# A two-layer macaron block on 8 cores: last weight rows subtracted on GpSimd, fp4 weights in three parts, the value bias inside the gelu, one reciprocal per head group, and a new step order

## The diff under test

The last row of Wk, Wq and Wv is loaded over 127 partitions, and POOL subtracts it in place; the bias row is loaded straight into its place. The twelve matmuls and three copies that did this are gone. The fp4 weights become three parts, gate, up and down, with semaphores of their own and on two DMA queues; POOL takes the end of the quantising of up and down, and the splitting of the bias rows becomes a step of its own. The value bias of the last attention is no longer a matmul ahead of each of 16 value products: the gelu adds it, once per group of heads. The sums of a head group are inverted by one instruction instead of two, and the product is made in two halves. The costs, the priorities and 21 priorities of single steps are new, so the order of steps on every engine is another one.

```diff
-    "weights": [("dve", 7.2), ("pool", 0.1), ("pe", 1.28), ("act", 0.7)], "less_row": [("pe", 3), ("act", 0.72)],
-    "x_stats": [("dve", 0.9), ("pool", 1.15)], "x_norm": [("act", 0.8)],
+    "weights": [("dve", 3.9), ("pe", 0.64), ("act", 0.46)], "bias_parts": [("pool", 2.9)],
+    "less_row": [("pool", 2.16)], "x_stats": [("dve", 0.9), ("pool", 1.15)], "x_norm": [("act", 0.8)],
     "x_quant": [("dve", 1.8), ("act", 0.4), ("pool", 2.15)], "x_turn": [("pe", 0.22), ("act", 0.26)],
...
-READY = {"weights": 7.0, "x_stats": 4.0}
+READY = {("weights", 0): 4.5, ("weights", 1): 5.5, ("weights", 2): 8.0, "x_stats": 3.6, "less_row": 17.0, "bias_parts": 18.0}
...
+SINGLE = {
+    ('x_quant', 0): 100, ('down', 3): -3, ('e_v', 14): -8, ('g', 5): 300, ('max', 1, 2, 1, 0): -8,
+    ('out_norm', 5): 8, ('x_quant', 3): -120, ('g', 13): 8, ('d_add', 4): -3, ('values', 25): -3,
+    ('n_norm', 11): 300, ('hidden', 0): -8, ('out_add', 7): 3, ('ff0', 0): -50, ('scores', 13): 50,
+    ('h_turn', 22): 8, ('n_turn', 14): -20, ('row_max', 0, 2): 50, ('values', 39): -20, ('d_hidden', 5): 8,
+    ('max', 0, 1, 0, 0): -120,
 }
...
-        WR = [slice(0, 6 * D), slice(6 * D, WR_N)]
+        WR = [slice(0, 3 * D), slice(3 * D, 6 * D), slice(6 * D, WR_N)]
...
+        last_rows = V[0].rearrange("p t h d -> p (t h d)")
+        cs = carver(V_END, V_END + HD)
+        last_rows = [last_rows[:, 0:HD], last_rows[:, HD:2 * HD], cs([HD])]
...
-            add(("weights", 0), banks=2)
-            add(("weights", 1), banks=1, parts=[("dve", 2.4), ("pool", 4.0), ("pe", 0.4), ("act", 0.5)])
+            add(("weights", 0), banks=1)
+            add(("weights", 1), banks=1, parts=[("dve", 2.3), ("pool", 3.1), ("pe", 0.8), ("act", 0.46)])
+            add(("weights", 2), banks=1, parts=[("dve", 2.1), ("pool", 2.9), ("pe", 0.4), ("act", 0.65)])
+            add(("bias_parts",))
             for p in range(GROUPS):
                 fp4(p)
                 if p < 3:
-                    add(("less_row", p), ("gate_up", 2 * p + 1), banks=2)
...
+        def load_weights(queue, k, name):
+
+
+            at = 3 * D * k
+            queue.dma_start(wr[:, at:at + 2 * D].rearrange("p (j n) -> p j n", j=2),
+                            A[name][0:256, :].rearrange("(j p) n -> p j n", p=P)).then_inc(s_ldwr[k], 16)
+            queue.dma_start(wr[0:96, at + 2 * D:at + 3 * D], A[name][256:GI, :]).then_inc(s_ldwr[k], 16)
+
...
+                    load_weights(sp, 1, "L0_ffn_w_up")
...
-            for k, (t, name) in enumerate(((Wk, "Wk"), (Wq, "Wq"), (Wv, "Wv"))):
-                sp.dma_start(t, A["L0_attn_" + name]).then_inc(s_ldw[k], 16)
-            sp.wait_ge(s_zero, 4)
-            for k, name in enumerate(("bk", "bq")):
-                sp.dma_start(brow[k][1:2, :], A["L0_attn_" + name].rearrange("(o n) -> o n", o=1)
-                             ).then_inc(s_ldr[k], 16)
-            sp.dma_start(brow[2][1:2, :].rearrange("o (a p) -> o a p", p=P),
-                         A["L0_attn_bv"].rearrange("p (o a) -> o a p", o=1),
-                         allow_slow_non_contiguous=True).then_inc(s_ldr[2], 16)
+            for k, (t, name) in enumerate(((Wk, "k"), (Wq, "q"), (Wv, "v"))):
+                sp.dma_start(t[0:D - 1, :], A["L0_attn_W" + name][0:D - 1, :]).then_inc(s_ldw[k], 16)
+                if name == "v":
+                    sp.dma_start(t[D - 1:D, :].rearrange("o (a p) -> o a p", p=P),
+                                 A["L0_attn_bv"].rearrange("p (o a) -> o a p", o=1),
+                                 allow_slow_non_contiguous=True).then_inc(s_ldw[k], 16)
+                else:
+                    sp.dma_start(t[D - 1:D, :], A["L0_attn_b" + name].rearrange("(o n) -> o n", o=1)
+                                 ).then_inc(s_ldw[k], 16)
+                sp.wait_ge(s_zero, k + 1)
+                sp.dma_start(last_rows[k][0:D - 1, :], A["L0_attn_W" + name][D - 1, :].partition_broadcast(D - 1)
+                             ).then_inc(s_ldw[k], 16)
             for name, at, n in (("L0_attn_bo", BIAS_O, D), ("L0_attn_b2", BIAS_2, D), ("L1_ffn_b2", BIAS_F2, D),
-                                ("L1_attn_bf", BIAS_F, D), ("L1_attn_bv", BIAS_V, FF)):
+                                ("L1_attn_bf", BIAS_F, D)):
                 sp.dma_start(wrow[at // P:(at + n) // P, :], A[name].rearrange("(a n) -> a n", n=P)
...
+            for k, last in enumerate((-1.0, -1.0, 0.0)):
+                v.memset(last_rows[k][96:P, :], last).then_inc(s_zero, 1)
...
+                if k:
+                    w = wr[:, WR[k]]
+                    to_fp4(w, wm[:, WR[k]], ws[:, 0, WR[k].start // BLK:WR[k].stop // BLK], w.shape[1] // BLK, s_wR, k, s_wq2)
...
+            def bias_parts():
...
+            def less_row(k):
+
+
+                pool.wait_ge(s_ldw[k], 16 * 3)
+                w = (Wk, Wq, Wv)[k]
+                for n in range(2):
+                    c = slice(512 * n, 512 * n + 512)
+                    last = v.tensor_tensor(w[:, c], w[:, c], last_rows[k][:, c], ALU.subtract)
+                last.then_inc(s_lrc, 1)
...
-            for k, name in enumerate(("L0_ffn_w_gate", "L0_ffn_w_up")):
-                if k == 0:
-                    act.wait_ge(s_set, 1)
-                act.dma_start(wr[:, 3 * D * k:3 * D * k + 2 * D].rearrange("p (j n) -> p j n", j=2),
-                              A[name][0:256, :].rearrange("(j p) n -> p j n", p=P)).then_inc(s_ld["wr"], 16)
-                act.dma_start(wr[0:96, 3 * D * k + 2 * D:3 * D * k + 3 * D], A[name][256:GI, :]
-                              ).then_inc(s_ld["wr"], 16)
-            act.dma_start(wr[:, 6 * D:6 * D + GI], A["L0_ffn_w_down"]).then_inc(s_ld["wr"], 16)
+            load_weights(act, 0, "L0_ffn_w_gate")
+            act.dma_start(wr[:, WR[2]], A["L0_ffn_w_down"]).then_inc(s_ldwr[2], 16)
...
-            def less_row(k):
-
-
-                act.wait_ge(s_lr, k + 1)
-                v.copy((Wk, Wq, Wv)[k], bank(bank_of["less_row", k], 2)).then_inc(s_lrc, 1)
...
+                for g in range(HGROUPS):
+                    o = GT[:, g, P * hf:P * hf + P]
+                    act.wait_ge(s_on, HGROUPS * hf + g + 1)
+                    v.activation(o, o, ACT.Gelu, bias=ebv[:, g:g + 1]).then_inc(s_og, 1)
...
-                dve.wait_ge(s_ld["wr"], 16 * 5)
+                dve.wait_ge(s_ldwr[k], 16 if k == 2 else 16 * 2)
...
+                me.wait(me.did(v.reciprocal(DN[k % 2], o[:, P:2 * P])))
                 for a in range(2):
                     r, other = slice(64 * a, 64 * a + 64), slice(64 - 64 * a, 128 - 64 * a)
-                    n = me.did(v.reciprocal(DN[k % 2][r, :], o[other, P:2 * P]))
-                me.wait(n)
-                v.tensor_tensor(GT[:, g, P * hf:P * hf + P], o[:, 0:P], DN[k % 2], ALU.mult).then_inc(s_on, 1)
+                    last = v.tensor_tensor(GT[r, g, P * hf:P * hf + P], o[r, 0:P], DN[k % 2][other, :], ALU.mult)
+                last.then_inc(s_on, 1)
...
-            def less_row(k):
-
-
-                b, t = bank_of["less_row", k], (Wk, Wq, Wv)[k]
-                pe.wait_ge(s_ldw[k], 16)
-                pe.wait_ge(s_ldr[k], 16)
-                pe.wait_ge(s_less, 2)
-                if k < 2:
-                    pe.wait_ge(s_one, k + 1)
-                for n in range(2):
-                    B[b + n].free(pe)
-                for n in range(2):
-                    c = slice(512 * n, 512 * n + 512)
-                    mm(bank(b + n), less, t[:, c], start=True, stop=False, skip_group_check=True)
-                    last = mm(bank(b + n), to_last, brow[k][:, c], start=False, stop=True, skip_group_check=True)
-                last.then_inc(s_lr, 1)
-                for n in range(2):
-                    B[b + n].read_by((s_lrc, k + 1))
 
             def turn(step, m, x, tiles, ready, turned, copied):
...
-                bias(o, BIAS_V, FF)
-                mm(o, xeT[:, P * (t % 2):P * (t % 2) + P], eWv[:, :], start=False, stop=True, skip_group_check=True
-                   ).then_inc(s_v, 1)
+                mm(o, xeT[:, P * (t % 2):P * (t % 2) + P], eWv[:, :], start=True, stop=True).then_inc(s_v, 1)
...
-                pe.wait_ge(s_og, j + 1)
                 b.free(pe)
                 bias(o[:, 0:P], BIAS_F, D)
                 for k in range(HGROUPS):
+                    pe.wait_ge(s_og, HGROUPS * j + k + 1)
                     last = mm(o[:, 0:P], GT[:, k, P * j:P * j + P], eWf[:, k, :], start=False,
```

More of the change, by code:

```diff
@@ L65 @@
 PICK, TRI, DIAG, EYE, MASK_END = 0, 2 * P, 2 * P + TPC * OWN, 3 * P + TPC * OWN, 3 * P + TPC * OWN + OWN
-BIAS_O, BIAS_2, BIAS_F2, BIAS_F, BIAS_V, BIAS_END = 0, 128, 256, 384, 512, 1024
+BIAS_O, BIAS_2, BIAS_F2, BIAS_F, BIAS_END = 0, 128, 256, 384, 512
 RINGS = (4, 8)
@@ L95 @@
     "turn_max": [("pe", 0.11), ("act", 0.18), ("sp", 0.1), ("hwdge", 1.2), ("maxima", 2)], "scores": [],
-    "values": [], "norm": [("dve", 2.1)], "gelu": [("act", 0.66)], "wf": [("pe", 1)],
```

(99 more changed lines are left out.)

18 lines of the change are left out of this document (5 added, 13 removed).

## What the kernel has to compute

```
x = src                                        # 1 x 2048 x 128, float32
x = x + 0.5 * L0_ffn(layernorm(x))             # fp4: down(silu(gate(x)) * up(x)), inner size 352
x = x + L0_attn(layernorm(x))                  # linear attention, 16 heads of 64, then a feed-forward of 512
x = x + 0.5 * L0_ffn(layernorm(x))
x = x + 0.5 * L1_ffn(layernorm(x))             # relu, 512 wide
x = x + L1_attn(layernorm(x))                  # causal softmax over 2048 rows, 16 heads
x = x + 0.5 * L1_ffn(layernorm(x))

fp4_linear(x, w):  xq, wq = quantise(x), quantise(w)   # blocks of 16, the grid 0 .. 6 times the block's scale
                   return xq @ wq.T
L0_attn:  q, k, v = src @ Wq + bq, src @ Wk + bk, src @ Wv + bv;  Q, K = elu(q) + 1, elu(k) + 1
          o = (Q @ (K.T @ v)) / (Q @ sum(K));  x1 = norm(src + o @ Wo + bo)
          return norm(x1 + gelu(x1 @ W1 + b1) @ W2 + b2)
L1_attn:  K = x @ Wk + bk;  V = x @ Wv + bv;  o = softmax(heads(x) @ K.T + causal) @ V
          return x + gelu(o) @ Wf + bf
```

## Baseline

| | before |
|---|---|
| time, median of 2 runs | 506.52 us (505.97 to 507.07) |
| the profiled execution's own time | 508.04 us |
| span of its slowest core, core 5 | 506.3 us (the eight: 497.6 to 506.3) |
| PE busy | 419.8 us, 83% of the span |
| DVE busy | 334.0 us, 66% |
| ACT busy | 271.1 us, 54% |
| POOL busy | 263.4 us, 52% |
| moved by DMA | 13.72 MB |
| mean granted TensorE clock, core 5 | 0.951 |

### One profiled run, no edit

How to read it: one execution, slowest core, us unless ns; L and a number is a source line. 1 busy time by engine, 2 the same in 40 slices (tenths; PEclk the granted TensorE clock), 3 DMA queues, 4 the chain that set the end, 5 groups by cost and what they waited for, 6 DMA issues and landing times.

```text
span 506.3 us, 10832 instructions; the slowest of 8 cores (497.6 to 506.3 us)
## 1 busy us (share of the span) xinstructions
PE 419.8 (83%) x3991; PEld 300.0 (59%) x3991; DVE 334.0 (66%) x822; ACT 271.1 (54%) x571; POOL 263.4 (52%) x504
## 2 busy tenths in 40 slices
PE   0167899999999999799999989998977776688875
PEld 0123365555537787788877968676654354466764
DVE  4955578787436646679998859764644848967231
ACT  1124367666553358288666695776754343574522
POOL 7275656664400024637957887989881744111220
PEclk9999789999999999899999999999998887889986
DMA  7545000000000000000000010041055142000000
GB/s 202 143 66 122 1 1 0 2 0 1 1 0 1 2 0 1 2 0 3 1 0 3 22 20 1 3 83 13 8 107 96 20 103 30 3 3 4 5 3 10
DMA packets 19983, 13.72 MB, mean 27 GB/s; under 512 B 6410, under 2 KB 19034, under 8 KB 19932
## 3 DMA queue, kind: packets, MB, share of 16 engines
q1 hardware_dynamic: 19020, 12.50, 12.0%
q10 hardware_dynamic: 912, 0.54, 0.4%
HBM read 10.78 MB, written 2.10 MB: 25 GB/s over the span
## 4 chain that ended last, share of the span: by engine, by line
PE 45%; DVE 20%; POOL 12%; ACT 8%; issue 7%; DMA 5%; SPq 2%; ACTq 0%; POOLq 0%; DVEq 0%
PE psum L1734 4%; PE psum L1667 4%; PE psum L1617 4%; PE psum L1819 4%; DVE arena L1506 4%; PE psum L1683 4%; PE psum L1990 4%; DMA arena<-scr_key_parts 3%; PE psum L1643 2%; POOL rs L820 2%; DVE arena L1421 2%; DMA arena<-in_L_ffn_w_down_dram 2%; PE psum L1804 2%; PE psum L1849 2%; ACT arena L1225 2%
## 5 line engine op out<-in xcount | busy, mean ns | idle before, releaser
L820 POOL TENSOR_TENSOR rs<-ve,mhalf 128x2 f32<-128x2 f32 (+1 forms) x58 | 40.1, 692 | 72.5 <-DVE ve L1319 72.5
L1506 DVE TENSOR_REDUCE arena<-psum 128x2 f32<-128x1024 f32 x40 | 46.6, 1218 | 14.3 <-PE psum L1934 10.0
L1225 ACT ACTIVATE arena<-psum 128x1024 f32<-128x1024 f32 (+1 forms) x40 | 33.4, 900 | 35.5 <-PE psum L1967 35.4
L947 POOL TENSOR_SCALAR_AFFINE_SELECT arena<-arena 16x32 f32<-16x32 f32 x128 | 21.6, 203 | 56.6 <-ACT arena L1225 56.6
L830 POOL TENSOR_TENSOR hv<-hv,hm 128x704 f32<-128x704 f32 x16 | 27.2, 1700 | 44.0 <-ACT hm L997 44.0
L1617 PE MATMUL psum<-WguT,xqT 128*128 128x352 f32 x128 | 42.8, 477 | 1.9 <-ACT xqT L1020 1.7
L1990 PE MATMUL psum<-arena,ones 128*32 128x128 f32 (+7 forms) x768 | 39.6, 256 | 2.9 <-issue 2.8
L1990 PE MATMUL psum<-arena 128*32 128x128 f32 (+7 forms) x768 | 39.7, 255 | 1.5 <-issue 1.0
L1990 PEld LDWEIGHTS psum<-arena 128*32 128x32 f32 x768 | 34.6, 116 | 6.3 <-issue 5.3
L1990 PEld LDWEIGHTS psum<-arena,ones 128*32 128x32 f32 x768 | 33.5, 116 | 3.9 <-issue 3.8
L1617 PEld LDWEIGHTS psum<-WguT,xqT 128*128 128x128 f32 x128 | 24.1, 197 | 15.3 <-issue 3.3
(11 more groups left out here) (194 smaller groups left out, 1102.7 us busy)
## 6 DMA issues: line engine op xcount, KB each, us to landing
scr_key_parts<-arena SPq DMA_DIRECT2D x8, 192.0 KB, 2.8
arena<-scr_key_parts SPq DMA_DIRECT2D x8, 192.0 KB
arena<-in_c_key_rows_dram SPq DMA_DIRECT2D x8, 128.0 KB
arena<-scr_key_parts SPq DMA_DIRECT2D x8, 128.0 KB
X<-in_L_attn_src_dram SPq DMA_DIRECT2D x3, 256.0 KB, 8.9
arena<-in_L_attn_Wk_dram SPq DMA_DIRECT2D x1, 512.0 KB, 13.5
arena<-in_L_attn_Wq_dram SPq DMA_DIRECT2D x1, 512.0 KB, 12.5
arena<-in_L_attn_Wv_dram SPq DMA_DIRECT2D x1, 512.0 KB, 12.4
```

Source lines behind the costliest of these rows:

```text
L820: last = v.tensor_tensor(r, ve[:, u, t:t + tiles], mhalf[:, :].to_broadcast([P, tiles]), ALU.pow)
L947: last = v.affine_select(x, x, pattern=[[0, 2], [1, OWN]], compare_op=ALU.is_ge, fill=nothing, base=0, channel_multiplier=-1)
L1225: v.activation(pr[:, slot(n), :, 0:w], both(("scores", n))[0][:, :, 0:w], ACT.Exp).then_inc(s_p, 1)
L1506: v.tensor_reduce(MXD[:, hf, g, :] if pp == GP else MXP[:, hf, g, pp, :, m], both(("max", hf, g, pp, m))[0], AX_X, ALU.max).then_inc(s_mxd, 1)
```

## A guess before measuring

TensorE was taken to bound the kernel for some 300 us after the start, more loosely near that stretch's end. 506.5 - 12 - 4 - 7 - 3 - 0.5 = 480, plus about 4 us of waits: 484 us, range 473 to 496.

## Measured

New time over old: 1.1452, so slower.

The changed kernel takes 580.94 us (579.27 us the fastest of 11 runs), the kernel before 508.15 us beside it; the ratio is 1.1452, with a 95% interval of 1.1414 to 1.1491. The forecast was 484 us, in a range of 473 to 496. The profiled execution took 581.99 us; the spans of its cores run from 572.6 to 580.3 us, and their mean granted TensorE clocks from 0.859 to 0.874. Four of the six experiments ran on a chip on which two to six of the eight cores had a lower granted clock than the others in every run but one and took some 20 us longer, so that the kernel before took 527.1 us there, and they are set against that; the other two ran on one where it took 508.25 us.

The account below looks back on a forecast made before the run.

Parts of the forecast that it names:

- The additional rows to load come behind what the first groups need, but may delay Wk a little: At the start: the extra weight rows load after what the first groups need, with perhaps a little delay; no term in us.
- a way to the other side: Larger loads and GpSimd's subtraction delay the first attention groups, the end awaits the key exchange: about 508 us; within 2%, 0.10.
- ... goes to GpSimd, which has room: Early in the kernel: subtracting the last weight rows moves from TensorE (15.4 us) to GpSimd, at 6 us there.
- The start: Before the first gate matmul (30.42 us): split fp4 weights and moved bias splitting end the quantising chain some 7 us sooner.
- The subtraction off TensorE: Early in the kernel: TensorE loses 15.4 us of last-row subtraction, some of which filled waits around 40 us; 12 us counted.
- The value bias: Last attention: 6.5 us of bias matmuls leave TensorE, part of them after 350 us; 4 us counted.
- The reciprocals: Eight head groups: one 954 ns reciprocal less each, 7.6 us of VectorE; perhaps 3 us on the path after the second product.
- The gelu by groups: At the end of the kernel: doing the gelu per group of heads gives about 0.5 us.
- The waits from the new order: New step order: some of the saving turns into waits for the layers' quantising chains, about 4 us added.

## Review

### Why the prediction was wrong

**The main cause of the 14.5%.** Rows 0 to 126 of Wk, Wq and Wv, and the last row of each broadcast over 127 partitions, are six transfers of 508 KB that each have only one of the 16 DMA engines at work, at 26 GB/s and 20 us apiece; before, a weight was one transfer of 128 rows. From 20 to 60 us the DMA share was 0.06, and from 20 to 45 us the trace has one packet under way for 24.6 us and never more than two. GpSimd's order has the subtraction of each weight ahead of the fp4 steps of the next groups, so it stood 86.5 us waiting for loads, and TensorE stood behind it (57.2 and 33.5 us of waits for these fp4 steps). With the six transfers cut into 112 and 15 rows, and nothing else touched, the kernel took 500.88 us where the kernel before took 508.25 and the changed one takes 580.94. The reverse edit shows it too: the kernel before, with its three weights loaded as 127 rows and one, took 576.7 us on a chip where it took 527.1 unedited.

The Trainium skill, DMA: Bandwidth & Descriptors, section "Why a DMA increments its semaphore by 16 and not by 1", says that a transfer is spread over the largest number of engines, up to 16, that divides its slowest dimension, and names 127 partitions as a case that gets one. The traces agree: from 10 to 20 us, when these loads run, the share of the 16 engines was 0.07 with 127 rows and 0.94 with 112 and 15 rows.

**"The additional rows to load come behind what the first groups need, but may delay Wk a little": the step that failed.** The prediction saw the loads, gave them no term in its sum and a small delay at most. By bytes that looks right: 1.5 MB more, at the 145 to 181 GB/s of the start before, would have been 8 to 11 us by my estimate. But the price went by the rows of a transfer, and the diff had their number in it, `0:D - 1`, in both kinds of load. The six transfers took 20 us each; GpSimd could start on Wk at 51.1 us, on Wq at 91.3 and on Wv at 137.8. The prediction had also named a way to the other side, that the larger loads hold up the first attention groups. That was the right way, but its 508 us was the size of a lost gain, where the trace shows a new wait of 86.5 us.

**"... goes to GpSimd, which has room": wrong by the order, not by the load.** GpSimd is busy 273.3 of 580.3 us, and it has room as an average; its six subtractions take 7.4 us, where 6 were counted. But its order is fixed, and a step in it that waits for a load stops every step behind it. With the six transfers as slow as they were, and the subtractions placed behind the fp4 steps of the first groups, the kernel took 510.9 us in the one of its two runs in which no core's granted clock fell below 0.91 (525.7 in the other, with two cores at 0.87), against 580.94 for the changed kernel and 500.88 with the transfers cut. So waiting for a slow transfer at the wrong place in a fixed order makes up some 70 of the 80 us, and 10 to 14 us stay with the slow transfers even so.

**What the rest of the sum was worth.** With the transfers cut, the gain is 7 us (508.25 to 500.88) and not the 22.5 (506.5 to 484) that were forecast. The numbers below set the slowest cores of the two kernels side by side, as time by which the one with the transfers cut is ahead.

- The start: 7 us counted, 10.8 measured. The first gate matmul came at 19.6 us in place of 30.4.
- The subtraction off TensorE: 12 us counted, about 1.5 seen. All 15.4 us of these matmuls ran between 34.9 and 61 us; by the first k matmul, at 55.3 us in place of 67.6, the lead is 12.3 us, 10.8 of them from the start. Without them TensorE did not bound that stretch: from 20 to 60 us it was busy 28.34 of 40 us, at a granted clock of 0.70, and GpSimd 37.89. The prediction took the rate of the stretch from 100 to 150 us, 48.70 of 50 us busy, for work that stood ahead of it. It said that the subtraction had filled waits, and took only 3.4 us off for it.
- The value bias: 4 us counted, nothing seen. The lead was 5.8 us at the first value projection and 5.2 at the last. TensorE was busy 40.53 of 50 us from 350 to 400 us, so that work taken off it only made room. The gelu that adds the bias costs ScalarE 2.7 us in eight pieces, where two pieces took 1.3.
- The reciprocals: the price was right. One of 128 x 128 takes 955 ns, one of 64 x 128 took 954, so half of them are saved, 7.6 us of VectorE; the product in two halves gives back 2.3 us (4.6 us in place of 2.3). At the last softmax value matmul the lead is 6.9 us, 1.7 more than at the last value projection, of the 3 that were counted.
- The gelu by groups: 0.5 us counted, not seen. Behind the last softmax value matmul the kernel before needs 17.7 us to its end and the one with the transfers cut 19.4, so that the lead at the end is 5.2.
- The waits from the new order, 4 us counted: not measured apart.
- Not in the sum at all: TensorE's clock. With the transfers cut, TensorE has 21.9 us of matmuls less than before, but is busy 415.6 us against 419.8. So the other matmuls show 17.7 us more busy time, at a mean granted clock of 0.921 against 0.951. In the first 60 us it was 0.80 in that core, where the cores before had 0.94 to 1.00. The granted clock from 20 to 60 us was 0.70, so TensorE was at its lower level, 1.2 GHz, for part of it, in which it worked in short pieces between fp4 steps. Before, the subtraction matmuls lay in that stretch. Whether filling its gaps again would bring the clock and the time back was not tried.

**What stays open.** From the first k matmul to the sums of the keys the kernel with the transfers cut needs 94.6 us in its slowest core, the kernel before 89.2. GpSimd's subtractions are not the reason: with two of them and the splitting of the bias rows moved past 80 us the kernel took 500.95 us, the same. The new order of steps is left, which was not tried by itself, and it stays open too how much of the missing gain is the lower clock of the first 60 us. Nor was it shown what the last 10 to 14 us of the slow transfers are. The cores differ by as much: in that run the spans go from 491.6 to 501.1 us, and the slowest has one of the two lowest clocks, 0.921 against 0.914 for the core with 500.9 us.

### What to carry to other kernels

Count the rows of a transfer before its bytes: 127 rows ran at a DMA share of 0.06, 112 and 15 at 0.94, so a row left out for the sake of a bias belongs in a small transfer of its own. Where every engine has a fixed order, look at what stands behind each step that waits for a load, and tell the scheduler when the load really lands: here that alone took the time from 580.9 us to 510.9 in the better of two runs. And price work that is taken off an engine by the stretch in which it ran, not by the engine's share of the whole span: 15.4 us of TensorE's matmuls, in a stretch that GpSimd's steps bounded once they were gone, were worth about 1.5 us.

### What was not expected of the hardware

- A 508 KB transfer of 127 rows takes 20 us (26 GB/s, a DMA share of 0.06). With only one row spread over 127 partitions left in this form, the weights still came 24 us apart; with only plain rows in it, in the kernel before, the time rose from 527.1 to 576.7 us.
- Slow transfers hold up their issuing engine and all that is issued behind them: three of SyncE's issues took 19.8 to 20.0 us each, and a 2 KB bias load behind three such transfers was waited for 50.2 us.
- With matmuls taken away, the granted clock of those that are left was lower: 0.921 against 0.951, with 17.7 us more busy time for them. That the one causes the other was not shown.
- A reciprocal on VectorE takes 955 ns on 128 partitions and 954 ns on 64.
